# The layers' normalised rows written by ScalarE instead of VectorE

### Which function is being tuned?

```python
def _layernorm(x, g, b):
    mu = x.mean(-1, keepdims=True)
    var = ((x - mu) ** 2).mean(-1, keepdims=True)
    return (x - mu) * jax.lax.rsqrt(var + EPS) * g + b
...
def _forward(x, ...):
    for i in range(DEPTH):                       # DEPTH = 4
        h = _layernorm(x, ln1_g[i], ln1_b[i])
        x = x + _linear_attn(h, Wq[i], Wk[i], Wv[i], Wo[i], bo[i])
        h = _layernorm(x, ln2_g[i], ln2_b[i])
        x = x + (gelu(h @ W1[i] + b1[i]) @ W2[i] + b2[i])
    return x
...
msgs = support[edge_col] * edge_val[:, None]
out = jax.ops.segment_sum(msgs, edge_row, num_segments=N_NODES)
```

### What was edited?

The writing of the rows leaves `calc_a` and `calc_c` and becomes the stages `rows_a` and `rows_c` of ScalarE, as an Identity activation with the statistics as scale and bias. In a turn `rows_a` is split by tile pairs: the first pair between the third and the fourth piece of the up product's first half, the others after it. The turning stages `norm_a` move one piece later. `rows_c` comes directly behind `calc_c`, except in a head, where the second follows the first batch's `norm_c`.

```diff
+def rows_a(l, a):
+    return [("rows_a", l, a, n) for n in range(len(pairs(batches(l)[a][1])))]
...
-    return attended(l, 0) + [("calc_c", l, 0)] + attends(l, 1) + [("EDGES",)] + joins(l, 1) + (
-        [("soften", 0, 1)] if l == 0 else []) + [("calc_c", l, 1)] + normed_c(l, 0) + [("bias", l, 0)]
+    return attended(l, 0) + [("calc_c", l, 0), ("rows_c", l, 0)] + attends(l, 1) + [("EDGES",)] + joins(l, 1) + (
+        [("soften", 0, 1)] if l == 0 else []) + [("calc_c", l, 1)] + normed_c(l, 0) + [("bias", l, 0), ("rows_c", l, 1)]
...
-        s += na[:1] + ups(l, g, 0, 3) + [("slot", 0)] + na[1:2] + ups(l, g, 1, 0, 1) + [("slot", 8)] + na[2:] + ups(l, g, 1, 1, 2)
+        ra = rows_a(n, a)
+        s += ra[:1] + ups(l, g, 0, 3) + [("slot", 0)] + na[:1] + ra[1:] + ups(l, g, 1, 0, 1) + [("slot", 8)] + na[1:] + ups(l, g, 1, 1, 2)
...
-        s += [("calc_c", l, g + 2)]
+        s += [("calc_c", l, g + 2), ("rows_c", l, g + 2)]
...
-        s += [("calc_a", n, NG - 1)]
+        s += [("calc_a", n, NG - 1)] + rows_a(n, NG - 1)
...
-    s = [("calc_a", n, 5), ("keys", n, 4), ("queries", n, 3, 0), ("kmax", n, 4), ("kexp", n, 4)] + normed_a(n, 5)
+    s = [("calc_a", n, 5), ("keys", n, 4), *rows_a(n, 5), ("queries", n, 3, 0), ("kmax", n, 4), ("kexp", n, 4)] + normed_a(n, 5)
...
         @block.scalar
...
+            def normalise(first, tiles, xh, ready):
+                for t in range(first, first + tiles):
+                    act.activation(xh[:, t % G, :], X[:, t, :], ACT.Identity, bias=NMR[:, t:t + 1],
+                                   scale=RSTD[:, t:t + 1]).then_inc(sem[ready], 1)
+
+            def rows_a(l, a, n):
+
+                first = batches(l)[a][0]
+                off, part = pairs(batches(l)[a][1])[n]
+                act.wait_ge(sem["sa_ready"], until("sa_ready", "calc_a", l, a))
+                last = (l, min(a, NG - 1) - 2) if a >= 2 else (l - 1, len(batches(l - 1)) - 1)
+                act.wait_ge(sem["row_ready"], until("row_ready", "ctx", *last))
+                normalise(first + off, part, key_rows(l, first // G), "xa_ready")
+
+            def rows_c(l, b):
+
+                first, tiles = C_BATCHES[b]
+                act.wait_ge(sem["sc_ready"], until("sc_ready", "calc_c", l, b))
+                if b >= 2:
+                    act.wait_ge(sem["t_ready"], until("t_ready", "norm_c", l, b - 1, LAST_PAIR[b - 1]))
+                elif l:
+                    act.wait_ge(sem["t_ready"], until("t_ready", "norm_c", l - 1, NG, LAST_PAIR[NG]))
+                normalise(first, tiles, XHC, "xc_ready")
...
         @block.vector
...
-            def normalise(first, tiles, src_, xh, ready):
-                for t in range(first, first + tiles):
-                    dve.tensor_scalar(xh[:, t % G, :], src_[:, t, :], RSTD[:, t:t + 1], NMR[:, t:t + 1],
-                                      ALU.mult, ALU.add).then_inc(sem[ready], 1)
...
                 stats(first, tiles, X)
-                normalise(first, tiles, X, key_rows(l, first // G), "xa_ready")
+                dve.sem_inc(sem["sa_ready"], 1)
...
                 stats(first, tiles, X)
-                if b >= 2:
-                    dve.wait_ge(sem["t_ready"], until("t_ready", "norm_c", l, b - 1, LAST_PAIR[b - 1]))
-                elif l:
-                    dve.wait_ge(sem["t_ready"], until("t_ready", "norm_c", l - 1, NG, LAST_PAIR[NG]))
-                normalise(first, tiles, X, XHC, "xc_ready")
+                dve.sem_inc(sem["sc_ready"], 1)
...
-                dve.wait_ge(sem["xc_ready"], until("xc_ready", "calc_c", l, b))
+                dve.wait_ge(sem["xc_ready"], until("xc_ready", "rows_c", l, b))
```

More of the change, by code:

```diff
@@ L72, in counts @@
     name, args = key[0], key[1:]
-    if name in ("calc_a", "norm_a", "keys", "ctx"):
+    if name in ("calc_a", "rows_a", "norm_a", "keys", "ctx"):
         first, tiles = batches(args[0])[args[1]]
-    if name in ("calc_c", "norm_c", "attend", "join"):
+    if name in ("calc_c", "rows_c", "norm_c", "attend", "join"):
         first, tiles = C_BATCHES[args[1]]
@@ L83, in counts @@
         "count": lambda: {"past": 1},
-        "calc_a": lambda: {"xa_ready": tiles},
+        "calc_a": lambda: {"sa_ready": 1},
+        "rows_a": lambda: {"xa_ready": pairs(tiles)[args[2]][1]},
         "norm_a": lambda: {"t_ready": 1, "t_done": 1},
@@ L101, in counts @@
         "join": lambda: {"row_done": 1},
-        "calc_c": lambda: {"xc_ready": tiles},
+        "calc_c": lambda: {"sc_ready": 1},
+        "rows_c": lambda: {"xc_ready": tiles},
         "norm_c": lambda: {"t_ready": 1, "t_done": 1},
@@ L259, in first_turn @@
         s += [("soften", l, 4)]
-    s += slotted(attended(l, 2), None, None, None, None, None, 8) + [("calc_c", l, 2), ("down", l, 0, 0, 0)] + turned_q(l, 4)[:2]
+    s += slotted(attended(l, 2), None, None, None, None, None, 8) + [("calc_c", l, 2), ("rows_c", l, 2), ("down", l, 0, 0, 0)] + turned_q(l, 4)[:2]
     s += [("slot", 2), ("down", l, 0, 0, 1)] + turned_q(l, 4)[2:] + [("sum", l, 0, 0), ("slot", 6)] + normed_c(l, 2)[:2]
@@ L915, in norm_a @@
                 else:
-                    pe.wait_ge(sem["xa_ready"], before("xa_ready", "calc_a", l, a) + off + part)
+                    pe.wait_ge(sem["xa_ready"], until("xa_ready", "rows_a", l, a, n))
                 turn_pair(before("t_ready", "norm_a", l, a, n), key_rows(l, first // G), first % G + off, part)
@@ L921, in norm_c @@
                 off, part = pairs(tiles)[n]
-                pe.wait_ge(sem["xc_ready"], before("xc_ready", "calc_c", l, b) + off + part)
+                pe.wait_ge(sem["xc_ready"], before("xc_ready", "rows_c", l, b) + off + part)
                 turn_pair(before("t_ready", "norm_c", l, b, n), XHC, first % G + off, part)
@@ L1390, in _ @@
                 "count": count, "nrm_0": nrm_0, "norm_a": norm_a, "norm_c": norm_c, "support": support, "keys": keys, "kexp": kexp, "ctx": context,
+                "rows_a": rows_a, "rows_c": rows_c,
                 "qexp": qexp, "turn_q": turn_q, "up": up, "norm_f": norm_f, "exp": exp, "sturn": sturn, "moved": moved,
```

### What did one profiled run look like?

One profiled execution on the slowest core, in us unless ns is written; L12 is line 12 of the kernel. 1 busy time (PEld: TensorE's weight loads), 2 busy tenths in 40 slices (PEclk: granted clock), 3 DMA queues, 4 the chain that ended last, 5 costly groups with the idle time before them and its releaser, 6 DMA issues.

```text
span 1793.2 us, 21860 instructions
## 1 busy us (share of the span) xinstructions
PE 1573.6 (88%) x6849; PEld 1208.5 (67%) x6849; DVE 1035.1 (58%) x2969; ACT 607.4 (34%) x1523; POOL 877.0 (49%) x897
## 2 busy tenths in 40 slices
PE   2787899999889999987899999988698888977898
PEld 1565677877767778775768777766486676653457
DVE  4986544452554365557667667645676465565551
ACT  5562534344234333322132333222211112235740
POOL 4207777777777762422564525450556356322210
PEclk9898999999999999999999999999899999988999
DMA  5101000000100011221222212131223123300002
GB/s 181 36 29 31 14 3 3 2 3 25 53 4 3 3 38 42 60 90 55 75 83 62 74 39 83 54 100 51 77 73 93 50 80 95 36 12 1 1 1 72
DMA packets 50258, 84.50 MB, mean 47 GB/s; under 512 B 21069, under 2 KB 34528, under 8 KB 49121
## 3 DMA queue, kind: packets, MB, share of 16 engines
q0 software_dynamic: 32656, 56.25, 11.4%
q1 hardware_dynamic: 17488, 26.86, 4.7%
HBM read 74.99 MB, written 8.07 MB: 46 GB/s over the span
## 4 chain that ended last, share of the span: by engine, by line
PE 43%; DVE 12%; issue 5%; POOL 2%; ACT 1%; DVEq 1%; DMA 0%; ACTq 0%; POOLq 0%
PE P L1069 12%; PE P L1082 8%; PE P L1053 6%; DVE AGG L1610 4%; PE P L933 3%; PE P L1222 2%; PE P L1134 2%; PE P L989 2%; PE P L906 2%; PE P L959 2%; DVE HOT L1583 1%; PE P L1144 1%; DVEq L1610 1%; DVE ST L1411 1%; POOL MSG L859 1%
## 5 line engine op out<-in xcount | busy, mean ns | idle before, releaser
L859 POOL DMA_INDIRECT MSG<-support_rows,REC x416 | 402.1, 967 | 492.3 <-PE P L1082 368.5
L842 POOL DMA_INDIRECT edge_records<-REC x392 | 388.5, 991 | 123.3 <-issue 123.0
L1053 PE MATMUL P<-big,W 128*128 128x250 f32 (+1 forms) x1280 | 369.4, 435 | 14.0 <-ACT UT L1347 7.7
L1069 PE MATMUL P<-W,UT 128*125 128x256 f32 x1600 | 355.0, 380 | 0.4
L1069 PEld LDWEIGHTS P<-W,UT 128*125 128x125 f32 x1600 | 296.8, 188 | 47.8 <-issue 5.0
L1053 PEld LDWEIGHTS P<-big,W 128*128 128x128 f32 x1280 | 239.9, 193 | 104.8 <-issue 13.3
L1610 DVE TENSOR_TENSOR AGG<-P,AGG 125x256 f32 x416 | 176.4, 424 | 192.5 <-PE P L1082 173.9
L1347 ACT ACTIVATE UT<-P,COLS 128x375 f32<-128x375 f32 (+1 forms) x320 | 165.5, 521 | 315.1 <-PE P L1053 314.8
L1082 PE MATMUL P<-MSG,HOT 128*125 128x256 f32 x832 | 208.3, 394 | 54.9 <-issue 22.3
L1082 PEld LDWEIGHTS P<-MSG,HOT 128*125 128x125 f32 x832 | 155.7, 193 | 101.5 <-DVE HOT L1583 47.1
L1239 ACT ACTIVATE big<-P,COLS 128x250 f32<-128x250 f32 (+1 forms) x240 | 110.2, 523 | 264.3 <-PE P L906 264.1
(11 more groups left out here) (236 smaller groups left out, 1827.1 us busy)
## 6 DMA issues: line engine op xcount, KB each, us to landing
W<-in_w SPq DMA_DIRECT2D x8, 1024.0 KB, 5.4
MSG<-support_rows,REC POOLq DMA_INDIRECT x416, 2.8
edge_records<-REC POOLq DMA_INDIRECT x392
AGG<-in_x SPq DMA_DIRECT2D x5, 625.0 KB
support_rows<-MSG SPq DMA_DIRECT2D x5, 625.0 KB
out<-X SPq DMA_DIRECT2D x6, 500.0 KB
WQK<-in_w_qk SPq DMA_DIRECT2D x8, 256.0 KB
WVO<-in_w_vo SPq DMA_DIRECT2D x4, 512.0 KB, 3.7
```

Source lines behind the costliest of these rows:

```text
L842: pool.indirect_dma_start(rec_d, bass.IndirectOffsetOnAxis(ap=REC0[:, e, 3:4].bitcast(I32), axis=0), REC0[:, e, :], None).then_inc(sent[i] ...
L859: pool.indirect_dma_start(MSG[:, n % UNIT, :], None, sup_d, bass.IndirectOffsetOnAxis(ap=REC3[:, n, 0:1].bitcast(I32), axis=0)).then_inc(s ...
L1053: mm = pe.matmul(WIDE[n % 2][:, 0:tiles * T], W1[:, k, j * 128:(j + 1) * 128], KX[g % 2][:, k, off * T:(off + tiles) * T], start=(k == 0), ...
L1069: mm = pe.matmul(row_bank(r)[0:T, i * D:(i + 1) * D], UT[h][:, j, at], W2[:, j, :], start=(j == 0), stop=(j == FB - 1))
```

### How long did it take before?

| | |
|---|---|
| time, median of 3 runs | 1794.83 us (1790.9 to 1802.5) |
| profiled execution | 1795.47 us, span 1793.2 us |
| busy: PE, DVE, ACT, POOL | 1573.6 us (88%), 1035.1 (58%), 607.4 (34%), 877.0 (49%) |
| PE busy, 170 to 620 us (layers 0 and 1, nearly no edge products) | 427.3 of 450 us |
| PE busy, 700 to 1500 us (turns with edge products) | 710.4 of 800 us |
| DVE in the stage that writes normalised rows | 61.64 us, 175 rows of tiles |

### What was predicted before the run?

The prediction took TensorE to bound the kernel. It set 12 us back from TensorE's waits against 8 us lost in turns without edges, net 4 us gained, for 1790 us, range 1776 to 1804.

### Faster or slower?

Slower: a run takes 1.9% more time than it did.

The change makes the kernel slower: 1829.07 us (median, 1825.27 to 1830.76) against 1792.87 us (1790.88 to 1802.5), ratio 1.0188, 95% interval 1.0147 to 1.0229. On another chip, in a later comparison, the same kernel took 1838.96 us against 1801.6, ratio 1.0193 (1.0140 to 1.0246). The profiled execution after has a span of 1826.8 us, 33.6 us over the 1793.2 of before.

The account below looks back on a forecast made before the run.

Parts of the forecast that it names:

- What bounds it: Where the change acts: TensorE bounds, busy 427 of 450 us in turns without edge products, 710 of 800 with them.
- Most of both is off the path: Across 175 row writes: VectorE's 61.6 us removed and ScalarE's about 103 us added mostly lie off the path.
- 12 us back: Turns with edges: a third to a half of TensorE's 29.5 us waiting for one-hot matrices and edge sums returns.
- 8 us lost: Six turns without edges: ScalarE's row writes delay bank drains, gelu, turning and keys, 1.5 to 2 us each.
- Heads: nothing: In the heads: a microsecond gained in one wait and half lost in another, counted as nothing.
- The strongest way to slower: In 12 turns with edges: ScalarE, held for VectorE's statistics, delays bank drains 1.5 us each, nothing recovered; about 1819 us.
- The write's duration: Each of 175 row writes: 588 ns on ScalarE against 411 on VectorE, so ScalarE gains about 103 us.

### Why was the prediction wrong?

The forecast was 1790 us, range 1776 to 1804, with 12% on slower by over 1%; measured were 1829 us, 1.9% slower.

**What bounds it: right.** TensorE does. Its idle time and its clock carry the loss: 16 us more busy time for the same matmuls, the rest idle.

**"Most of both is off the path": this step failed, and it is the main cause.** The forecast reckoned a row write on ScalarE by duration, and looked for its price in turns without edge products. It put nothing down for the layer's last turn. There the rows of the next layer's batch 4 (three tiles) stand ahead of the context, and their statistics need the feed-forward sum of that very turn. On VectorE this harmed nothing, since it had nothing urgent behind; on ScalarE, in order, the copies of the turned keys stood behind it, and the context, which is next on TensorE, behind the copies. Three waits of 6.14 to 6.15 us with the low clock after them made 7.1, 8.3 and 7.3 us, 22.7 of the 34 us that the traces differ by over the layers; a second trace of the changed kernel has 7.3, 8.4 and 8.1. Shown three ways: with only these rows written behind the context the kernel took 1807.4 us (0.5% over the kernel before) instead of 1.9% over; with only the wait put into the kernel before, and no row write moved, it lost 0.7%; with only these 9 of 175 writes moved to ScalarE it lost 1.0%.

**"12 us back" from waits for one-hot matrices and edge sums: wrong.** The forecast took a third to a half of 29.5 us for VectorE's backlog. After the change these waits were still 27.2 us. Nor do they follow VectorE's load elsewhere: in eight traces they are 29.5, 31.2 and 27.0 us where VectorE writes all or nearly all rows, 28.9 where it writes 75, and 27.2, 29.2, 29.9 and 28.8 where it writes none. That reads as the rhythm of the pair of engines, not as backlog. In the first turn of layer 3 the kernel before shows two of them:

```profile
1273.92 1.10 PE L1082 MATMUL P<-MSG,HOT 128*125 128x256 f32 x4 [0.78 <-DVE AGG L1610]
1275.25 1.13 PE L1082 MATMUL P<-MSG,HOT 128*125 128x256 f32 x4 [0.23 <-DVE AGG L1610]
```

and after, with 60 us of work off VectorE, they are the same to the hundredth:

```profile
1307.27 1.10 PE L1089 MATMUL P<-MSG,HOT 128*125 128x256 f32 x4 [0.78 <-DVE AGG L1633]
1308.60 1.13 PE L1089 MATMUL P<-MSG,HOT 128*125 128x256 f32 x4 [0.23 <-DVE AGG L1633]
```

Only where edge products stand directly behind a batch's statistics did the relief arrive: in the heads of layers 2 and 3 the stretches up to the second statistics fell by 1.58 and 1.21 us (1.55 and 1.19 in a second trace), and by at most 0.2 us where VectorE kept all or nearly all rows. The rest of layer 2 is 2.7 us shorter than in the trace of before, but so it is, by 2.1 to 4.0 us, in every other trace, also where all rows stayed on VectorE; that is no gain of the change.

**"8 us lost" in the turns without edge products: the mechanism right, the sum wrong.** The forecast's own product, six turns at 1.5 to 2 us, is 9 to 12 us and not 8. Four such turns of layer 0 lost 7.67 us, 1.9 each on average, and the stretch with layer 1's head and its first turns 3.48, so 11.2 together: the price of a turn held. With only the feed-forward rows on ScalarE layer 0's four turns lost 1.49 us, 0.5 in each of its three turns that have such rows, which is the late drain of the turned queries; the pairs between the up pieces make some 1.5 a turn, by subtraction: two waits of 0.45 us after the first pair in one such turn, and the turning moved a piece later.

**"Heads: nothing": wrong.** What VectorE's relief gave (2.8 us) was more than taken in the first turns of layers 2 and 3, +1.69 and +3.58 us: ScalarE stood 3.65 and 4.00 us for statistics with the gelu table load and two gelus behind it, and TensorE waited 1.23 and 1.24 us for them, which it hadn't before (its wait for the rows themselves went from 1.70 and 1.98 us to 0.41 and 2.28). The wait isn't all of it: 1.64 and 2.48 us of the two losses are busy time of TensorE, the same matmuls at a lower clock. With the head's second rows written behind the first up piece the waits for gelu went, and the two stretches measured +1.26 and -0.07, but in the heads of layers 0 and 1 TensorE now waited 1.64 us for rows, and at 1809.5 us on a chip where the kernel before took 1801.6 the whole isn't shown to gain.

**The strongest way to slower** named the right mechanism, ScalarE held for VectorE's statistics, and put it into the turns with edge products, 1.5 us in each of 12. There it cost next to nothing (+0.37 us in the rest of layer 1, +0.26 in that of layer 3). The edge products in those turns may be what hides it; no run took them away. It bites in the last turns and the heads.

**The write's duration** was foreseen (588 ns; 590 measured) and isn't the main cause: the three tails lost 17.9 us with no write moved, and 22.9 with nine. ScalarE's busy time rose by 81 us and not by 103, in part as neighbouring writes overlap. By the Trainium skill, "ScalarE: Activation LUTs", section "What ACT_TABLE_LOAD costs", an activation takes 186 ns and 0.833 ns for each element, and 93 ns more for each scale or bias read by pointer; worked out for 256 elements and two pointers this is an estimate of 585 ns, and the trace agrees (median 587). The section also says that activations in a row overlap by some 93 ns, and here five writes took 2.57 us together, less than five times 590.

### What carries over to other kernels?

When work moves to another engine, its duration is the smaller question: look up what it waits for, and what stands behind it in that engine's order, at every place where the stage occurs, the rare ones (last turn, head) above all. A wait for a late input belongs directly ahead of its user and behind all work that is ready; here moving nine writes behind the ready work brought the loss down from 1.9% to 0.5%. And a wait of the bounding engine for another is backlog only if it grows with that engine's load; where two engines hand buffers back and forth, as with the edge products here, taking other work away can change nothing.

### What did the runs show of the hardware?

TensorE's clock fell after the idle stretches in the last turns and made the loss larger. Windows of the trace after, around the wait in layer 1's last turn (the columns: window, its length, busy us and instructions of PE, PEld, DVE, ACT and POOL, then the granted clock):

```profile
787.50:797.40 9.90, 9.90 (x49) 8.51 (x47) 4.20 (x10) 1.80 (x5) 4.14 (x5) 1.00 0.29 93
797.40:803.60 6.20, 0.07 (x1) 0.01 (x1) 3.94 (x22) 1.97 (x5) 0.00 (x0) 0.94 0.00 0
803.60:807.10 3.50, 3.48 (x10) 3.02 (x11) 0.00 (x0) 0.91 (x3) 0.00 (x0) 0.50 0.00 0
```

Full clock while TensorE was busy, 6.2 us idle, and then 3.5 us of work at a granted clock of 0.50, the lower of its two levels (1.2 of 2.4 GHz). The tail lost 8.32 us: the wait, 6.15 less the 0.41 of before, and 2.6 more for the low clock; in the first tail, where the 3.5 us behind the wait show 0.57, 1.4 more. The Trainium skill, "TensorE: Matmul & The Clock Gate", section "What's actually happening", tells of these two levels and that an idle engine drops to the lower; the trace agrees. The loss of 22.7 us thus is 17.2 of waiting and 5.5 of clock.

A short wait, though, is followed by the low clock in one execution and not in another. The changed kernel's two traces, at the same matmul behind the same wait, in a part that no kernel here changes (first trace, then second):

```profile
121.28 0.40 PE L913 MATMUL P<-ident,XHC 125*128 125x125 f32 x2 [1.24 <-ACT big L1282]
121.30:126.30 5.00, 4.84 (x23) 3.95 (x24) 4.93 (x10) 4.11 (x11) 0.00 (x0) 1.00 0.00 0
...
125.32 0.65 PE L913 MATMUL P<-ident,XHC 125*128 125x125 f32 x2 [1.24 <-ACT big L1282]
125.30:130.30 5.00, 4.98 (x17) 4.21 (x18) 4.93 (x10) 3.05 (x8) 0.00 (x0) 0.67 0.00 0
```

From 70 to 170 us the granted clock is 0.95 in the first trace and 0.91 in the second, and between VectorE's marks there the second takes 3.1 us longer; the traces with only the feed-forward rows moved and with the head's rows moved too are like the second. The times go with it: of the 25 runs of the kernel before, the eleven under 1797 us had a mean granted clock of 0.972 to 0.976, the six over 1804 us 0.968 to 0.971. A difference of a few microseconds in one stretch of one trace can be this alone.

The last thing is that the layers run beside a chain that they don't set: GpSimd's edge records were there 0.7 us after VectorE asked for them in the profiled execution before, and 5.7 us after in one of the experiments'. With so little slack, a delay of the records can be part of the kernel's time in one execution and hidden in the next. Whether it has a part in the spread of the kernel before (1790 to 1808 us) wasn't tried.
